# Narrow matmuls in column and row groups, seven more quarter tiles in parts, and a later routing of block 1

### What does this kernel compute?

```python
def ffn(x, router_w, w1, b1, w2, b2):             # C = 128, F = 512, E = 8, K = 2
    logits = einsum('tc,ec->te', x, router_w)
    top_w, top_idx = top_k(softmax(logits), K)    # then normalised to sum 1
    h = relu(einsum('tc,efc->tef', x, w1) + b1)
    y = einsum('tef,ecf->tec', h, w2) + b2        # weighted by top_w, summed over experts
def attn(x, ...):                                 # 4 heads, 16 key and 32 value rows each
    z = tanh((x + delta * mu_x) @ W_x1.T)         # 160 channels: 5 x 32
    r, w, k, v, g = five projections of x + delta * mu_i(z)
    w = -exp(tanh(x_w @ A_w.T) @ B_w.T + b_w)     # the decay
    o_t = q_t (S + u * k_t v_t);  S = exp(w_t) * S + k_t v_t      # u is the bonus
    o = (o - mean) / sqrt(var + EPS) * gn_weight + gn_bias        # by head
    return (o * silu(g)) @ W_o.T
x = x + 0.5 * ffn(layernorm(x));  x = x + attn(layernorm(x));  x = x + 0.5 * ffn(layernorm(x))
```

### What does the change do?

Seven further quarters go in parts. The logits take the router as the stationary side (32 columns, of which 8 are its own) in fp32, in four column groups of 128 tokens each, two accumulating rounds. The second z matmul and the variance are cut into four column groups of 128 tokens too; what was produced in the token layout by the old forms is now turned by a 32 x 32 block transpose on VectorE. The bonus matmul uses only rows 64 to 127 and stands directly behind the decay matmul, which uses rows 0 to 63; both now stand behind the value projection. The routing of block 1 begins at step 25 and no longer at step 14.

```diff
+def route_from(k):
+    return 25 if k == 1 else PREP[k] + T_RT if k else 1
...
-    return max(4 * (k * E + (c + 1) * EQ - GS) + 4, PREP[k] + T_RT + route_slots(k) if k else 0)
+    return max(4 * (k * E + (c + 1) * EQ - GS) + 4, route_from(k) + route_slots(k) if k else 0)
...
+EXTRA = (77,81,117,118,161,162,170,)
...
-    return n >= FC and n % FC < (1 if scans else FP) and n not in LATE or by_vector(n)
+    return n >= FC and n % FC < (1 if scans else FP) and n not in LATE or n in EXTRA or by_vector(n)
...
 # TensorE, logits
-                    pe.wait_ge(rw_r, 1)
-                for t in range(4):
-                    dst = A[3][:, t * 2 * E:(t + 1) * 2 * E]
-                    for x in (xlo, xhi):
-                        last = mm(dst, x[:, k % NB, t * P:(t + 1) * P], rwh[:, :, :].rearrange("p k e -> p (k e)"),
+                    pe.wait_ge(vec_l, 16)
+                for x in (xlo, xhi):
+                    for c in range(4):
+                        last = mm(A[3][32 * c:32 * c + 32, 0:P], w(W_RT, 32), spread(x[:, k % NB, :].bitcast(F32), c),
                                   start=(x is xlo), stop=(x is xhi))
 # TensorE, second z matmul
-                    mm(A[2][0:32, :], w(W_X1 + P, 32), xm, start=True, stop=True).then_inc(z_p, 1)
+                    for c in range(4):
+                        last = mm(A[2][32 * c:32 * c + 32, 0:P], w(W_X1 + P, 32), xm[:, c * P:(c + 1) * P], start=True, stop=True)
+                    last.then_inc(z_p, 1)
 # TensorE, decay and bonus
                 if t == T_PR + 1:
-                    pe.wait_ge(aw_r, i + 1)
-                    mm(A[0][:, :], w(W_B, P, slice(0, 64)), aw[0:64, :], start=True, stop=True).then_inc(wb_r, 1)
                     pe.wait_ge(q_r, i + 1)
                     pe.wait_ge(u_r, 5 * i + 4)
                     proj(i, 2, W_V, 3)
+                    pe.wait_ge(aw_r, i + 1)
+                    pe.wait_ge(quk_r, i + 1)
+                    mm(A[0][:, :], w(W_B, P, slice(0, 64)), aw[0:64, :], start=True, stop=True).then_inc(wb_r, 1)
+                    mm(A[1][:, :], const[64:P, C_BET:C_BET + P], quk[64:P, :], start=True, stop=True).then_inc(bet, 1)
                 if t == T_PR + 2:
-                    pe.wait_ge(quk_r, i + 1)
-                    mm(A[1][:, :], const[:, C_BET:C_BET + P], quk[:, :], start=True, stop=True).then_inc(bet, 1)
 # TensorE, variance
-                        last = mm(A[1][:, c * NH:(c + 1) * NH], sq[:, c * P:(c + 1) * P], const[:, C_AVG:C_AVG + NH],
+                        last = mm(A[1][32 * c:32 * c + 32, 0:P], const[:, C_AVG:C_AVG + 32], spread(sq, c),
 # ScalarE
-                    act.activation(z1, A[2][0:32, :], ACT.Tanh).then_inc(z_r, 1)
+                    for c in range(4):
+                        last = act.activation(z1[:, c * P:(c + 1) * P], A[2][32 * c:32 * c + 32, 0:P], ACT.Tanh)
+                    last.then_inc(z_r, 1)
 # VectorE, routing step 0 and variance
-                    parts = A[3][:, 0:8 * E].rearrange("p (t k e) -> p t e k", k=2, e=E)
-                    link(dve.tensor_reduce(L, parts, AX.X, ALU.add))
+                    link(dve.transpose(turn[:, b, :], A[3][:, 0:P]))
...
-                    dve.tensor_scalar(hvar, A[1][:, 0:4 * NH], EPS, None, ALU.add).then_inc(hv_r, 1)
+                    link(dve.transpose(hturn, A[1][:, 0:P]))
+                    dve.tensor_scalar(hvar.rearrange("p (t h) -> p t h", h=NH),
+                                      hturn.rearrange("p (t j) -> p t j", t=4)[:, :, 0:NH], EPS, None, ALU.add).then_inc(hv_r, 1)
...
+def spread(x, c):
+    return x.rearrange("p (t c q) -> p c t q", t=4, c=4)[:, c]
```

More of the change, by code:

```diff
@@ L163, in program @@
         const = sb("const", [P, C_ALL])
-        rwh = sb("rwh", [P, 2, E], F32R)
-        lsum = sb("lsum", [P, 8, E])
+        turn = sb("turn", [P, NB, P])
         mv = sb("mv", [P, 8, 2])
@@ L198, in program @@
         o = sb("o", [P, NT])
-        hvar, hrow = quk[:, 0:4 * NH], quk[:, 4 * NH:8 * NH]
+        hvar, hrow, hturn = quk[:, 0:4 * NH], quk[:, 4 * NH:8 * NH], quk[:, P:2 * P]
         qs = sb("qs", [P, QS, NT])
@@ L225, in program @@
         g_in = [sem(f"g_in{k}") for k in range(GS // EQ)]
-        w1hi_s, w1lo_s, rw_r, out_done = sem("w1hi_s"), sem("w1lo_s"), sem("rw_r"), sem("out_done")
+        w1hi_s, w1lo_s, out_done = sem("w1hi_s"), sem("w1lo_s"), sem("out_done")
         ln_src, ln_mv, ln_var, ln_rsd, ln_rst, ln_nrm, ln_T = (sem(n) for n in ("ln_src", "ln_mv", "ln_var", "ln_rsd", "ln_rst", "ln_nrm", "ln_T"))
@@ L323, in _ @@
                 for k in range(1, BLOCKS):
-                    if n == PREP[k] + T_RT + route_slots(k):
+                    if n == route_from(k) + route_slots(k):
                         gates_to_rows(k)
@@ L650, in attend @@
                 if t == T_PR + 1:
+                    act.wait_ge(pr, 5 * i + 4)
+                    act.activation(v[:, :], A[2][:, :], ACT.Copy).then_inc(v_r, 1)
                     act.wait_ge(wb_r, i + 1)
                     act.activation(dec[:, :], A[0][:, :], ACT.Exp, bias=w(W_BW, 1)).then_inc(e_r, 1)
-                    act.wait_ge(pr, 5 * i + 4)
-                    act.activation(v[:, :], A[2][:, :], ACT.Copy).then_inc(v_r, 1)
                 if t == T_PR + 2:
@@ L741, in m @@
                     return rt[:, n, 4 * b:4 * b + 4]
-                L = lsum[:, 4 * b:4 * b + 4]
+                L = turn[:, b, :].rearrange("p (t e) -> p t e", t=4)[:, :, 0:E]
                 if step == 0:
                     dve.wait_ge(lg, k + 1)
-                    parts = A[3][:, 0:8 * E].rearrange("p (t k e) -> p t e k", k=2, e=E)
-                    link(dve.tensor_reduce(L, parts, AX.X, ALU.add))
+                    link(dve.transpose(turn[:, b, :], A[3][:, 0:P]))
                     link(dve.tensor_reduce(r(0), L, AX.X, ALU.max))
@@ L825, in prepare @@
                     route(k, 0)
-                for step in route_steps(k, t - T_RT):
+                for step in route_steps(k, t + PREP[k] - route_from(k)):
                     route(k, step)
@@ L906, in _ @@
             stats(0, None)
-            dve.wait_ge(vec_l, 16)
-            link(dve.tensor_copy(rwh[:, 0, :], w(W_RT, E)))
-            dve.tensor_tensor(rwh[:, 1, :], w(W_RT, E), rwh[:, 0, :], ALU.subtract).then_inc(rw_r, 1)
             scales(0)
@@ L928, in _ @@
                 if 1 <= n < 4:
-                    for step in route_steps(0, n - 1):
+                    for step in route_steps(0, n - route_from(0)):
                         route(0, step)
@@ L1102, in lay_out @@
     c[:, C_AVG:C_AVG + P] = same
-    c[:, C_BET:C_BET + P] = sh_k[:, None] == sh_v[None, :]
+    c[64:P, C_BET:C_BET + P] = (sh_k[64:P, None] - NH) == sh_v[None, :] % NH
     c[:, C_TIE:C_TIE + 64] = np.tile(E - np.arange(E), 8)[None, :]
```

### What does the profiler show before the change?

How to read it: one execution, slowest core, us unless ns; L and a number is a source line. 1 busy time by engine, 2 the same in 40 slices (tenths; PEclk the granted TensorE clock), 3 DMA queues, 4 the chain that set the end, 5 groups by cost and what they waited for, 6 DMA issues and landing times.

```text
span 487.7 us, 6344 instructions
## 1 busy us (share of the span) xinstructions
PE 476.4 (98%) x1882; PEld 303.6 (62%) x1882; DVE 383.2 (79%) x705; ACT 335.8 (69%) x566; POOL 249.2 (51%) x266
## 2 busy tenths in 40 slices
PE   8998999999999999999999999999999999999996
PEld 4665776465656646555754755656566555787785
DVE  3879977859976895996596899936659995687876
ACT  3776777677757667774766777646777655788884
POOL 1655663627885161886516168734615874431322
PEclk9999999999999999999999999999999999999999
DMA  7760210148410016830003554111037511003200
GB/s 251 225 248 34 87 44 22 46 127 255 136 42 3 1 45 187 215 118 0 1 2 130 152 159 166 44 65 43 1 107 209 162 65 44 0 1 129 68 1 22
DMA packets 21297, 44.59 MB, mean 91 GB/s; under 512 B 3856, under 2 KB 4240, under 8 KB 21264
## 3 DMA queue, kind: packets, MB, share of 16 engines
q1 hardware_dynamic: 14928, 32.66, 21.0%
q10 hardware_dynamic: 6336, 11.54, 8.0%
HBM read 40.91 MB, written 3.28 MB: 91 GB/s over the span
## 4 chain that ended last, share of the span: by engine, by line
PE 73%; issue 9%; DVE 9%; POOL 5%; ACT 4%; DMA 1%; POOLq 0%; ACTq 0%; DVEq 0%
PE Y L392 16%; PE U L358 10%; PE U L362 9%; PE U L359 9%; PE Y L383 5%; PE Y L385 5%; PE Y L388 5%; PE A L465 3%; DVE hid_lo L791 2%; PE A L457 2%; POOL xT L948 2%; POOL qs L989 2%; PE A L451 2%; DVE gy L800 1%; ACT xnt L564 1%
## 5 line engine op out<-in xcount | busy, mean ns | idle before, releaser
L948 POOL TENSOR_TENSOR xT<-xT,gy 128x512 f32<-128x512 f32 x63 | 83.5, 1326 | 142.3 <-DVE gy L800 142.2
L358 PE MATMUL U<-xhi,w1lo 128*128 128x512 f32 x256 | 149.0, 582 | 3.7 <-DVE w1lo L699 2.0
L791 DVE TENSOR_TENSOR hid_lo<-hid,hid_hi 128x512 fp32r<-128x512 f32 x133 | 112.4, 853 | 29.4 <-ACT hid_hi L590 28.2
L592 ACT ACTIVATE hid<-U,small 128x512 f32<-128x512 f32 x135 | 92.5, 688 | 48.1 <-PE U L362 45.3
L392 PE MATMUL Y<-hid,w 128*128 128x512 f32 (+1 forms) x242 | 123.0, 589 | 0.0
L589 ACT ACTIVATE hid<-U,small 128x512 f32<-128x512 f32 x121 | 83.4, 689 | 44.7 <-PE U L362 40.3
L362 PE MATMUL U<-xlo,w1hi 128*128 128x512 f32 x256 | 100.8, 394 | 0.0
L359 PE MATMUL U<-xhi,w1hi 128*128 128x512 f32 x256 | 100.6, 393 | 0.0
L989 POOL TENSOR_TENSOR qs<-q,pool_a 128x512 f32<-128x512 f32 x64 | 79.2, 1238 | 16.0 <-DVE pool_a L849 16.0
L358 PEld LDWEIGHTS U<-xhi,w1lo 128*128 128x128 f32 x256 | 48.1, 188 | 62.1 <-issue 35.6
L590 ACT ACTIVATE hid_hi<-U,small 128x512 fp32r<-128x512 f32 x121 | 82.8, 684 | 0.0
(11 more groups left out here) (136 smaller groups left out, 544.2 us busy)
## 6 DMA issues: line engine op xcount, KB each, us to landing
G<-gate_dram SPq DMA_DIRECT2D x32, 512.0 KB, 4.0
vb<-v_dram ACTq DMA_DIRECT2D x44, 256.0 KB, 3.5
vb<-v_dram SPq DMA_DIRECT2D x20, 256.0 KB, 4.3
pool_a<-wexp_dram SPq DMA_DIRECT2D x8, 256.0 KB, 7.1
w<-wexp_dram SPq DMA_DIRECT2D x8, 256.0 KB, 7.2
v_dram<-v SPq DMA_DIRECT2D x8, 256.0 KB, 2.2
xnt<-xtok_dram SPq DMA_DIRECT2D x4, 256.0 KB, 4.8
xT<-xT_dram SPq DMA_DIRECT2D x4, 256.0 KB, 7.1
```

The costliest lines, as they stand in the source:

```text
L358: mm(dst, w1lo[:, e, f, :], xhi[:, k % NB, :], start=True, stop=False)
L592: act.activation(hid[:, n % HS, :], U[n % 2][:, :], ACT.Relu, bias=bias).then_inc(h_f, 1)
L791: dve.tensor_tensor(hid_lo[:, c, :], hid[:, n % HS, :], hid_hi[:, c, :], ALU.subtract).then_inc(h_lo, 1)
L948: pool.tensor_tensor(xT[:, h, b, :], xT[:, h, b, :], gy[:, g % 2, :], ALU.add).then_inc(acc, 1)
```

### How long did it take before?

| | before |
|---|---|
| median of 3 runs | 489.09 us (488.98 to 489.19) |
| the profiled execution | 489.56 us, span 487.7 us |
| TensorE busy | 476.4 us (98%), 1882 matmul records |
| VectorE busy | 383.2 us (79%) |
| ScalarE busy | 335.8 us (69%) |
| GpSimd busy | 249.2 us (51%) |
| granted TensorE clock | 9 of 9 in all 40 slices |
| TensorE waits for VectorE's low part of w1 | 2.0 us, 2 times |
| TensorE waits for ScalarE's high part of the hidden tile | 1.5 us, 4 times |
| share of the chain that ended last | TensorE 73%, issue 9%, VectorE 9%, GpSimd 5%, ScalarE 4% |

### Did it help?

The edit saved 1.6% of the run time.

The changed kernel takes 481.26 us (481.19 to 481.31, 4 runs) against 489.11 us before: a ratio of 0.984 with a 95% interval of 0.9823 to 0.9857. It is 7.85 us faster.

The account below looks back on a forecast made before the run. TensorE was taken to bound the kernel. Savings of 1.3, 3.4, 2.5, 2.1 and 2.6 us sum to 11.9 us, less 3 us for weight loads, giving 480.2 us, between 477.0 and 484.0 us.

Parts of the forecast that it names:

- The main cause: TensorE, busy 476.4 of 487.7 us, bounds the kernel; what its stream loses, the end loses if other engines keep up.
- the seven parts: Seven quarter tiles changed from plain to parts: a loop step of 1.37 us instead of 1.55 us, 1.3 us in all.
- Column groups overlap: On TensorE, four matmuls of 128 columns in four column groups overlap and take 0.42 us.
- The narrow terms: Savings on TensorE: second z matmul 2.5 us in four units, variance 2.1 us, logits 2.6 us in eight blocks.
- The 3 us taken off for weight loads: Deduction from the 11.9 us sum: weight loads, sixteen per block of logits, may hold up short matmuls in groups.
- the pair: Bonus matmul beside the decay matmul in separate row halves: about one matmul less per unit, 3.4 us saved.
- the later routing: Block 1's routing behind the weight splitting: spared TensorE waits counted as even with later gates and extra VectorE and ScalarE work.
- the strongest way to end slower: Short groups don't overlap, logits cost 6 us more, late block 1 gates 2 us: about 492 us; slower overall 0.04.

### Why was the prediction nearly right, and which steps of it missed?

The forecast was 480.2 us, between 477.0 and 484.0 us, and faster; 481.26 us were measured, 7.85 us gained where 8.9 us were forecast.

**The main cause** was named rightly: TensorE is at 98% and at the full granted clock, so what its instruction stream loses, the end mostly loses. The narrow matmuls are the largest share: with the logits, the second z matmul and the variance in their old forms the changed kernel takes 485.63 us, 4.3 us more than the 481.35 us of the unaltered one. With the decay and bonus matmuls apart it takes 483.44 us, 2.1 us more. With the routing of block 1 back at its old steps it takes 482.51 us, 1.2 us more. With the seven quarter tiles plain again it takes 481.40 us, the same within the spread of the runs. The four shares add up to 7.6 us of the 8.4 us by which the two kernels differed on one chip (489.72 less 481.35). They aren't independent: the changed kernel loses 0.96 us at step 238, and that loss goes away when the narrow matmuls, the routing or the seven parts are undone, so each of these three shares is smaller by 1.0 us than what the part saves elsewhere.

**Column groups overlap, as forecast.** It was reckoned that four matmuls of 128 columns in four column groups take 0.42 us, from the reduction that does four of 512 columns in 1.06 us, less three quarters of a matmul's 0.86 us. Their records took 0.42 us.

**The narrow terms were sized too large, 7.2 us where the steps show 5.3.** The forecast took for the logits and the variance the busy time of their records (0.96 and 0.95 us). But a record holds fill and drain, which run under the neighbours. Measured from their start to the start of the next matmul, the old variance held TensorE for 0.81 us and the old logits for 0.81 to 0.88 us, and the new ones hold it for 0.35 and 0.57 us. The second reason is a gap that the forecast put at nothing: where TensorE has nothing to wait for, the narrow variance and logits start 0.32 us behind a split matmul ahead of them, and the old forms started 0.23 us behind it. That takes 0.1 us off each of them, about 1.0 us of the 1.9 us that were missed; only the two blocks of logits ahead of which TensorE waits in either kernel gained 0.3 us each. The second z matmul stood 0.32 us behind already, as it used 32 columns before too, and went from 0.97 to 0.35 us. In all the variance gained 1.4 us and not 2.1, the logits 1.4 us and not 2.6; z gained 2.5 us, as forecast. The Trainium skill has it that the drain of one matmul overlaps the fill of the next (TensorE: Matmul & The Clock Gate, Step-by-step: what each phase is for). The trace agrees: the up matmuls have records of 0.39 us and start 0.23 us apart.

**The 3 us taken off for weight loads was the wrong reason for a needed deduction.** Sixteen short loads per block of logits held up next to nothing: two rounds started 0.21 to 0.25 us apart, where a quarter of a plain matmul of 512 columns is about 0.21 us. What took time away were waits on other engines that a faster TensorE runs into: 1.4 us around the pair, which now needs the bonus product a step earlier, 1.0 us at the mixing matmuls behind z, and 1.0 us at step 238. That these 3.4 us are near the 3 us is luck, and so is part of the total: the later routing, counted as even, gave 1.2 us, and a wait for the layer norm that was not counted fell away (0.66 us at step 133).

**The pair** of decay and bonus matmul, side by side in the two halves of the rows, was reckoned at 3.4 us; its steps gained 3.4 us, and the kernel 2.1 us, because of those waits. The forecast counted the matmul and not the earlier time at which its operand must be there: ScalarE makes four activations and VectorE one product in that time, and in the third unit an expert block's high part stands between them too, so that this step lost 0.85 us of its 0.86.

**The seven parts**, quarter tiles whose down projection goes as three split matmuls, were reckoned at 1.3 us. Their steps gained 1.2 us, but undoing them alone cost nothing. Without them the loss of 1.0 us at step 238 is gone: there the gates of block 7 arrive when VectorE has already waited 3.6 us (1.7 us with the parts undone), and TensorE then waits 0.7 us for a low part that VectorE hasn't made yet. The extra work of the seven parts isn't the cause by itself, since with the routing put back (a wait of 2.0 us for the gates) or the narrow matmuls put back (no wait) the loss is gone too. Why the gates come late is open.

**The later routing** of block 1 was counted as even and gives 1.2 to 1.3 us: with nothing but this move the kernel before goes from 489.71 to 488.40 us. It takes 3.5 us of delay away at steps 17 to 23 and makes 2.3 us of new delay at steps 31 and 37, as VectorE comes 1.5 us later to the last combine of block 0. The gates of block 1 came early enough; no wait for them shows.

That the short groups would not overlap, with 492 us in the end, was the strongest way to end slower. It didn't come about: the groups ran side by side, as above.

### What carries over to other kernels?

Price a matmul by the distance between the starts of its neighbours and not by its record, and take out of a saving what its consumer, one or two steps on, still has to wait for: here the narrow matmuls were reckoned at 7.2 us by their records, saved 5.3 us at their places and 4.3 us in the end. When one engine is near 100%, compare the two traces step by step; a gain at one place (1.2 us in seven quarters) can be lost at another that is a hundred steps away, and only undoing the part alone shows it. Shares found in this way aren't independent: one loss of 1.0 us vanished with any of three parts. Narrow outputs are worth cutting into column groups: with 32 or fewer result rows and the small matrix as weights, four groups of 128 tokens held TensorE for 0.35 us, where the undivided z matmul held it for 0.97 us and the variance, with the tokens as weights, for 0.81 us. Add 0.1 us for the gap ahead of the group where it follows matmuls over the full array, and on VectorE 0.31 us for turning the result back.

### What did the runs show of the hardware?

A matmul that uses only 32 columns of the array starts later behind a split matmul that uses all of it: 0.32 us from start to start, where one over the full array follows at 0.22 to 0.24 us. The second z matmul had this gap in both kernels, the logits and the variance only in their narrow form.

The time of the gate transfers depends on the kernel around them more than was expected: the same four 512 KB loads had a median of 4.4 us to landing before and 6.0 and 5.9 us in two profiles of the changed kernel, with about the same bytes moved overall (44.59 and 44.60 MB). No run here shows what they met.

The unaltered kernel before took 489.11, 489.71 and 489.72 us on three occasions, the last two on different chips, and the changed one 481.26 and 481.35 us. So 0.6 us can lie between occasions, as much as some of the terms. The shares of the pair, the narrow matmuls and the routing compare runs on the first of these two chips with the changed kernel on the second, on which the kernel before took the same time within 0.01 us.
